# One S5 block with conditioning: from group 3 on, x is normalised in columns, with its token factors sent through memory

## The chip, the cores and the metric

The kernel runs on one core of one Trainium2 chip. The time is the device time of the kernel in microseconds (us), as the median of several runs. One more execution was recorded by the profiler; all rows shown below come from it.

## The reference, cut to what matters

```python
def _ln(x):                                    # over the last axis, the 256 features
    return (x - x.mean(-1)) * rsqrt(x.var(-1) + 1e-05)

mod = t @ Wm + bm                              # (16, 6*256), one row for a sequence
shift_a, scale_a, gate_a, shift_ff, scale_ff, gate_ff = split(mod, 6)
y_mod = _ln(y) * (1 + scale_a[:, None]) + shift_a[:, None]
a_y = _s5(y_mod, ...)       # Bu = y_mod @ B_bar.T (64 complex); scan over the 256 tokens; 2 Re(xs @ C) + D_diag * y_mod
y = y + gate_a[:, None] * a_y
scale_c, shift_c = split(t @ Wc + bc, 2)
y_norm = _ln(y) * (1 + scale_c[:, None]) + shift_c[:, None]
y_mod = y_norm * (1 + scale_ff[:, None]) + shift_ff[:, None]
h = gelu(y_mod @ W1 + b1)                      # 256 -> 1024
return y + gate_ff[:, None] * (h @ W2 + b2)    # 1024 -> 256
```

The input x is 16 sequences of 256 tokens with 256 features, all float32. A layer norm needs, for each token, a factor (rstd) and an offset (-mean * rstd).

## The kernel before

The 16 sequences go in 8 groups of two (`SEQ`, `NG`). A group has 512 tokens. The residual y is kept in columns: features on the partitions (two blocks of 128, `ND`), tokens along the row, as y[P, group, 2, 512]. Every matmul has columns as its moving operand, and every float32 product is made of three passes over rounded high and low parts (`split_product`, lines 1089 to 1092), so for each product an operand is split on ScalarE (high part) and VectorE (low part).

x comes in twice: once in rows (tokens on the partitions, tile `xs`, 5 buffers for groups, `XR`), for the mean and variance of a token, and once in columns straight into y. One group passes these operations, and each belongs to one engine:

- VectorE `stats_of_x` (line 488) takes mean and variance of the rows; GpSimd `rstd_of_x` (342) makes the factors and `normalise_x` (357) writes the normalised rows xn; TensorE `turn_x` (1126) transposes xn into `ps_p` with 4 transposes a sequence (line 1135); ScalarE `high_u` (898) and VectorE `low_u` (512) apply scale_a and split into uh and ul; ScalarE `make_skip` (908) makes the term D_diag * y_mod from the same transposed values in `ps_p`; VectorE `add_skip` (521) adds it to y.
- TensorE `sum_drive` (1140) multiplies by B. Then come the rotation, the scan and the rotation back (`swap_drive`, `rotate_cos`, `rotate_sin`, `make_drive`, `scan`, `swap_scanned`, `back_cos`, `back_sin`, `make_state`, `high_state`, `low_state`), TensorE `sum_states` (1153), and VectorE `make_y1` (595).
- `turn_y1` (1167) transposes y to rows, `stats_of_y1` (605) and `rstd_of_y1` (367) make the factors of the second norm, ScalarE `normalise_y1` (939) writes yn, `turn_yn` (1179) turns it back, `make_v`, `high_v`, `low_v` scale and split it.
- The feed-forward part runs over 8 slices f of 128 hidden features: TensorE `f1` (1095), ScalarE `gelu` (885, twice: once plain, once rounded), VectorE `low_h` (637), TensorE `f2` (1110); then VectorE `make_out` (647), with b2 added by GpSimd in `add_last_bias` (383), and the stores on SyncE.

Nothing is scheduled at run time. Each engine has its own list of operations, written out by hand, and waits on semaphores. After a prologue there is one loop over stages k from 3 on; a stage handles the x side of group k, the second norm of group k-1, and the feed-forward part of group k-2. The loops stand at lines 468 (GpSimd), 849 (VectorE), 1064 (ScalarE) and 1320 (TensorE). SyncE issues all loads first (lines 312 to 329) and then the stores in order (330).

Of the kernel before, what the change touches and what calls it, by code (L numbers as in the profile page):

```python
# [11 lines left out]
P = 128  # L12
# [18 lines left out]

def cond_seq_kernel(nc, pk_in, bt_in, cab_in, wall_in, xr_in, xt_in, w1_in, w2_in, out):

# [12 lines left out]
    HS = 4  # L46
    XR = 5
    N_CHUNK = 4
# [9 lines left out]
    with ExitStack() as ctx:  # L58
# [57 lines left out]
        neg_a, neg_b = sb("neg_a", [P, NT]), sb("neg_b", [P, NT])  # L116
        rstd_a, rstd_b = sb("rstd_a", [P, NT]), sb("rstd_b", [P, NT])
        off_b = sb("off_b", [P, NT])
        xn = sb("xn", [P, NT, D])
        yn = sb("yn", [P, NT, D])  # L120
        uh, ul = sb("uh", [P, ND, GT], F32R), sb("ul", [P, ND, GT], F32R)
# [218 lines left out]
        def _(pool):  # L340
            @of_unit
            def rstd_of_x(u):
                if u < SEQ:
                    pool.wait_ge(var_a_made, u + 1)
                    pool.tensor_tensor(rstd_a[:, tiles(u)], var_a[:, tiles(u)], minus_half[:, tiles(u)], ALU.pow)\
                        .then_inc(rstd_a_made, 1)
                    return
                pool.wait_ge(stats_a_made, seqs(u))
                if u == SEQ:
                    pool.wait_ge(xn_made, TS * SEQ)  # L350
                pool.tensor_tensor(var_a[:, :], mv_a[:, :, 1], ln_eps[:, :], ALU.add).then_inc(var_a_made, 1)
# [13 lines left out]

            @of_unit
# [100 lines left out]
            normalise_x(2, 0)  # L467
            for k in range(3, NG + 4):
                add_last_bias(k - 4, 1)
                normalise_x(k - 1, 1)  # L470
                rstd_of_y1(k - 1)
                rstd_of_x(k + 1)
                add_last_bias(k - 3, 0)
                normalise_x(k, 0)

        @block.vector
        def _(dve):
# [33 lines left out]
            @of_group  # L511
            def low_u(g, i):
                s = SEQ * g + i
                dve.wait_ge(u_high, s + 1)
                for d in range(ND):
                    dve.scalar_tensor_tensor(out=ul[:, d, slot(s)], in0=bank(ps_p, s, d), scalar=of(mod, SCALE_A + d, s),  # L516
                                             in1=uh[:, d, slot(s)].bitcast(F32), op0=ALU.mult, op1=ALU.subtract)\
                       .then_inc(u_low, 1)

            @of_group  # L520
            def add_skip(g, i):
                s = SEQ * g + i
                if i == 0:
                    dve.wait_ge(xt_loaded[g], 16)
                dve.wait_ge(e_made, s + 1)
                dve.tensor_tensor(y[:, g, :, slot(s)], y[:, g, :, slot(s)], skip[:, :, slot(s)], ALU.add).then_inc(ex_made, 1)
# [320 lines left out]
            stats_of_y1(1, 1)  # L847
            add_skip(2, 0)
            for k in range(3, NG + 3):
                stats_of_x(k, 0)  # L850
                low_h(k - 3, 4)
                rotate_cos(k - 1, 1)
                rotate_sin(k)
                make_drive(k)
                stats_of_x(k, 1)
                scan(k)
                low_h(k - 3, 5)
                low_h(k - 3, 6)
                back_cos(k)
                back_sin(k)  # L860
                make_state(k)
                high_state(k)
# [4 lines left out]
                low_h(k - 3, 7)  # L867
                make_y1(k - 1, 0)
                make_out(k - 3)
                make_y1(k - 1, 1)  # L870
                low_h(k - 2, 0)
                low_u(k, 0)
                low_h(k - 2, 1)
                low_h(k - 2, 2)
                low_u(k, 1)
                rotate_cos(k, 0)
                stats_of_y1(k - 1, 0)
                stats_of_y1(k - 1, 1)
                low_h(k - 2, 3)
                add_skip(k, 0)  # L880

        @block.scalar
        def _(act):
# [12 lines left out]
            def high_u(g, i):  # L896
                s = SEQ * g + i
                if s == 0:
                    act.wait_ge(scale_made, 1)
                act.wait_ge(xn_turned, s + 1)  # L900
                if g >= 1:
                    act.wait_ge(bu_summed, s + 1 - SEQ)
                for d in range(ND):
                    last = act.activation(uh[:, d, slot(s)], bank(ps_p, s, d), ACT.Copy, scale=of(mod, SCALE_A + d, s))  # L904
                last.then_inc(u_high, 1)
# [156 lines left out]
            make_v(1, 0)  # L1062
            make_v(1, 1)
            for k in range(3, NG + 3):
                high_v(k - 2, 0)
                high_v(k - 2, 1)
                gelu(k - 3, 7)
                gelu(k - 2, 0)
                gelu(k - 2, 1)
                high_u(k, 0)  # L1070
                gelu(k - 2, 2)
                make_skip(k, 0)
                high_u(k, 1)
                gelu(k - 2, 3)
                make_skip(k, 1)
                swap_drive(k, 0)
                gelu(k - 2, 4)
                swap_drive(k, 1)
                normalise_y1(k - 1, 0)
                gelu(k - 2, 5)  # L1080
                normalise_y1(k - 1, 1)
                gelu(k - 2, 6)
                swap_scanned(k + 1)
                make_v(k - 1, 0)
                make_v(k - 1, 1)

        @block.tensor
        def _(pe):
# [225 lines left out]
            f2(0, 5)  # L1314
            f2(0, 6)
            sum_states(2, 0)
            sum_states(2, 1)
            f1(1, 0)
            f2(0, 7)
            for k in range(3, NG + 2):  # L1320
                f1(k - 2, 1)
                turn_x(k, 0)
                f1(k - 2, 2)
                turn_y1(k - 1, 0)
                turn_y1(k - 1, 1)
                f2(k - 2, 0)
                turn_x(k, 1)
                f1(k - 2, 3)
                sum_drive(k, 0)
                f1(k - 2, 4)  # L1330
                f2(k - 2, 1)
                sum_drive(k, 1)
                f1(k - 2, 5)
                f2(k - 2, 2)
                f1(k - 2, 6)
                turn_yn(k - 1, 0)
                f2(k - 2, 3)
# [53 lines left out]
```

## Time and profile before

| what | value |
|---|---|
| median of 3 runs | 258.06 us (258.03 to 258.39) |
| the profiled execution, its own time | 258.85 us |
| its span, first to last instruction | 257.0 us |
| TensorE busy | 249.7 us, 97% |
| VectorE busy | 195.2 us, 76% |
| ScalarE busy | 182.8 us, 71% |
| GpSimd busy | 97.7 us, 38% |
| mean granted TensorE clock | 0.986 |

The shares of the page are means over a prologue of some 60 us, five full stages and a tail. Busy time of an instruction includes the part in which it overlaps the next one on its engine, so the pace of an engine is read from the starts of its instructions in the timeline, and the busy time of a stage from the windows.

### The profile page before, as it was taken

To read this page: it belongs to the slowest core of one execution; us is meant where nothing else is said; L and a number is where in the kernel's file an instruction comes from. 1 tells how busy PE (TensorE), PEld (TensorE's weight loads), DVE (VectorE), ACT (ScalarE), POOL (GpSimd) and SP (SyncE) were. 2 spreads that over 40 slices of the span, in tenths; PEclk is the share of its full clock that TensorE was granted. 3 is DMA by queue.
4 is the path that set the end of the run, shared out by engine and by line. 5 is a ranking of instruction groups with operands and counts; after the bars stand their busy time and mean duration, and the time that the engine had idled before them with its cause. 6 is when DMAs were issued, how large, how long until landed. Compare 5 with 4: busy or idle time off the path is not lost.

```text
span 257.0 us, 3909 instructions
## 1 busy us (share of the span) xinstructions
PE 249.7 (97%) x1268; PEld 206.8 (80%) x1268; DVE 195.2 (76%) x464; ACT 182.8 (71%) x344; POOL 97.7 (38%) x139
## 2 busy tenths in 40 slices
PE   6899999999999999999999999999999999999994
PEld 5878676888888888888888888888888888888882
DVE  4799999899877995799759976998678966335222
ACT  2389998698678965899289947895689746745530
POOL 4227319135902592059403870359018004500000
PEclk9869999999999999999999999999999999999999
DMA  6999900600020002000010002000200020002002
GB/s 199 418 401 397 358 11 0 234 16 0 3 82 0 3 1 82 0 4 0 33 49 3 0 0 85 1 0 0 84 0 0 0 82 3 1 0 84 0 0 82
DMA packets 9331, 17.44 MB, mean 68 GB/s; under 512 B 864, under 2 KB 5088, under 8 KB 9184
## 3 DMA queue, kind: packets, MB, share of 16 engines
q1 hardware_dynamic: 8880, 16.78, 17.8%
q10 hardware_dynamic: 432, 0.43, 0.5%
q8 instruction: 10, 0.16, 0.3%
q14 instruction: 9, 0.07, 0.1%
HBM read 13.01 MB, written 4.19 MB: 67 GB/s over the span
## 4 chain that ended last, share of the span: by engine, by line
PE 81%; DVE 9%; issue 5%; POOL 2%; DMA 1%; ACT 1%; DVEq 0%; POOLq 0%; ACTq 0%
PE ps_ff L1090 12%; PE ps_ff L1092 11%; PE ps_ff L1091 11%; PE ps_h L1090 11%; PE ps_h L1092 11%; PE ps_h L1091 11%; PE ps_q L1184 2%; PE ps_q L1174 2%; PE ps_p L1090 2%; PE ps_p L1092 2%; PE ps_p L1091 2%; PE ps_p L1135 2%; DMA pk<-in_pk 1%; DVE y L600 1%; DVE stats_a L492 1%
## 5 line engine op out<-in xcount | busy, mean ns | idle before, releaser
L891 ACT ACTIVATE h<-ps_h,pk 128x512 f32<-128x512 f32 x64 | 44.3, 692 | 47.3 <-PE ps_h L1092 46.6
L639 DVE TENSOR_TENSOR hl<-h,hh 128x512 fp32r<-128x512 f32 x64 | 43.4, 689 | 17.3 <-ACT hh L892 17.3
L1090 PE MATMUL ps_ff<-hh,w2l 128*128 128x512 f32 x128 | 52.1, 407 | 0.2 <-DVE hl L639 0.2
L1090 PE MATMUL ps_h<-vh,w1l 128*128 128x512 f32 x128 | 51.7, 404 | 0.1
L1092 PE MATMUL ps_h<-vh,w1h 128*128 128x512 f32 x128 | 50.3, 393 | 0.0
L1092 PE MATMUL ps_ff<-hh,w2h 128*128 128x512 f32 x128 | 50.2, 392 | 0.0
L1091 PE MATMUL ps_h<-vl,w1h 128*128 128x512 f32 x128 | 50.0, 391 | 0.0
L1091 PE MATMUL ps_ff<-hl,w2h 128*128 128x512 f32 x128 | 49.9, 389 | 0.0
L892 ACT ACTIVATE hh<-ps_h,pk 128x512 fp32r<-128x512 f32 x64 | 44.2, 691 | 0.0
L374 POOL TENSOR_TENSOR var_b<-mv_b,ln_eps 128x4 f32<-128x4 f32 x7 | 3.5, 499 | 85.0 <-DVE mv_b L614 85.0
L1092 PEld LDWEIGHTS ps_h<-vh,w1h 128*128 128x128 f32 x128 | 24.1, 188 | 5.6
L1092 PEld LDWEIGHTS ps_ff<-hh,w2h 128*128 128x128 f32 x128 | 24.0, 188 | 5.6
L1090 PEld LDWEIGHTS ps_ff<-hh,w2l 128*128 128x128 f32 x128 | 24.1, 188 | 4.9 <-issue 0.6
L1090 PEld LDWEIGHTS ps_h<-vh,w1l 128*128 128x128 f32 x128 | 24.0, 188 | 4.9 <-DVE vl L633 0.6
L1091 PEld LDWEIGHTS ps_ff<-hl,w2h 128*128 128x128 f32 x128 | 24.1, 188 | 4.5
L1091 PEld LDWEIGHTS ps_h<-vl,w1h 128*128 128x128 f32 x128 | 24.1, 188 | 3.9
L363 POOL TENSOR_SCALAR xn<-xs,neg_a,rstd_a 128x256 f32<-128x256 f32 x28 | 26.7, 960 | 0.2
L389 POOL TENSOR_SCALAR y<-y,gate_b 128x256 f32<-128x256 f32 x32 | 25.6, 812 | 0.0
L643 DVE SCALAR_TENSOR_TENSOR y<-ps_ff,mod,y 128x256 f32<-128x256 f32 x32 | 13.3, 477 | 15.3 <-PE ps_ff L1092 15.3
L516 DVE SCALAR_TENSOR_TENSOR ul<-ps_p,mod,uh 128x256 fp32r<-128x256 f32 x32 | 14.0, 478 | 11.4 <-ACT uh L904 11.4
L904 ACT ACTIVATE uh<-ps_p,mod 128x256 fp32r<-128x256 f32 x32 | 13.4, 473 | 9.1 <-PE ps_p L1135 9.1
L958 ACT ACTIVATE v<-ps_q,shift_v,scale_v 128x256 f32<-128x256 f32 x32 | 15.7, 564 | 1.6 <-PE ps_q L1184 1.5
(162 smaller groups left out, 462.1 us busy)
## 6 DMA issues: line engine op xcount, KB each, us to landing
y<-in_xt SPq DMA_DIRECT2D x8, 512.0 KB, 11.1
xs<-in_xr SPq DMA_DIRECT2D x7, 512.0 KB, 12.2
out_y<-y SPq DMA_DIRECT2D x14, 256.0 KB, 2.5
wall<-in_wall SPq DMA_DIRECT2D x1, 1280.0 KB, 12.0
w<-in_w SPq DMA_DIRECT2D x2, 512.0 KB, 10.2
y<-in_w SPq DMA_DIRECT2D x2, 512.0 KB, 13.5
wall<-in_wall SPq DMA_DIRECT2D x3, 256.0 KB, 6.8
xs<-in_xr SPq DMA_DIRECT2D x2, 256.0 KB, 4.5
```

What stands on the lines that cost most here:

```text
L363: pool.tensor_scalar(xn[:, t, :], x_rows(s, j), neg_a[:, t:t + 1], rstd_a[:, t:t + 1], ALU.add, ALU.mult).then_inc(xn_made, 1)
L389: last = pool.tensor_scalar(y_cols(s, d), y_cols(s, d), of(gate_b2, d, s), 1.0, ALU.add, ALU.mult)
L516: dve.scalar_tensor_tensor(out=ul[:, d, slot(s)], in0=bank(ps_p, s, d), scalar=of(mod, SCALE_A + d, s), in1=uh[:, d, slot(s)].bitcast(F32) ...
L639: dve.tensor_tensor(hl[:, f % HS, :], h[:, f % HS, :], hh[:, f % HS, :].bitcast(F32), ALU.subtract)\
L643: return dve.scalar_tensor_tensor(out=y_cols(s, d), in0=ps_ff[:, d, slot(s)], scalar=of(mod, GATE_F + d, s), in1=y_cols(s, d), op0=ALU.mul ...
L891: act.activation(h[:, f % HS, :], ps_h[:, f % 2, :], ACT.Gelu_apprx_tanh, bias=vec(V_B1 + f))
L892: act.activation(hh[:, f % HS, :], ps_h[:, f % 2, :], ACT.Gelu_apprx_tanh, bias=vec(V_B1 + f))\
L904: last = act.activation(uh[:, d, slot(s)], bank(ps_p, s, d), ACT.Copy, scale=of(mod, SCALE_A + d, s))
L958: last = act.activation(v[:, d, slot(s)], bank(ps_q, s, d), ACT.Identity, scale=of(scale_v, d, s), bias=of(shift_v, d, s))
L1090: pe.matmul(dst, wl, ah, start=start, stop=False)
L1091: pe.matmul(dst, wh, al, start=False, stop=False)
L1092: return pe.matmul(dst, wh, ah, start=False, stop=stop)
```

## The change

From group 3 on (`G0 = 3`) xn is no longer written in rows. GpSimd makes the factors and the offsets of the group's 512 tokens in one tile `terms_a[128, 2, 4]`. SyncE writes them to a small tensor `terms` in memory, laid out token after token, so that each 4-byte value is a piece of its own (1024 pieces for a group), waits for that write, and reads them back to all 128 partitions as `spread[128, 2, 512]`. VectorE then normalises the columns that already lie in y, with two whole-group instructions into `xc` (the memory of xn). `high_u` and `low_u` read xc and not `ps_p`. The skip term moves from ScalarE (`make_skip`) to GpSimd (`lay_skip`). `turn_x` is gone for these groups. `XR` is 4. The lists of all four engines from stage 3 on are written in a new order.

```diff
+            def spread_terms(g):                                   # SyncE
+                sp.wait_ge(off_a_made, g - G0 + 1)
+                sp.dma_start(terms[g - G0].rearrange("v t p -> p v t"), terms_a[:, :, :],
+                             allow_slow_non_contiguous=True).then_inc(terms_out, 16)
+                sp.wait_ge(terms_out, 16 * (g - G0 + 1))
+                if g > G0:
+                    sp.wait_ge(xc_made, g - G0)
+                sp.dma_start(spread[:, :, :], terms[g - G0].rearrange("v t p -> v (t p)").partition_broadcast(P))\
+                  .then_inc(terms_spread, 16)
-            for s in range(NB - SEQ):
-                sp.wait_ge(out_made, s + 1)
-                sp.dma_start(out[s // SEQ, :, :, slot(s)], y[:, s // SEQ, :, slot(s)]).then_inc(stored, 16)
+            for g in range(NG - 1):
+                if g + G0 < NG:
+                    spread_terms(g + G0)
+                store(SEQ * g)
+                store(SEQ * g + 1)
...
+                if g > G0:                                         # GpSimd, rstd_of_x
+                    pool.wait_ge(terms_out, 16 * (g - G0))
                 pool.tensor_tensor(rstd_a[:, :], var_a[:, :], minus_half[:, :], ALU.pow).then_inc(rstd_a_made, 1)
+                if g >= G0:
+                    pool.wait_ge(rstd_a_made, u + 1)
+                    pool.tensor_tensor(off_a[:, :], neg_a[:, :], rstd_a[:, :], ALU.mult).then_inc(off_a_made, 1)
...
+            def lay_skip(g, i):                                    # GpSimd
+                s = SEQ * g + i
+                pool.wait_ge(xc_made, g - G0 + 1)
+                pool.wait_ge(ex_made, s + 1 - SEQ)
+                for d in range(ND):
+                    last = pool.tensor_scalar(skip[:, d, slot(s)], xc[:, d, slot(s)], of(skip_scale, d, s),
+                                              of(skip_shift, d, s), ALU.mult, ALU.add)
...
-            for k in range(3, NG + 4):
-                add_last_bias(k - 4, 1)
-                normalise_x(k - 1, 1)
-                rstd_of_y1(k - 1)
+            normalise_x(2, 1)
+            rstd_of_y1(2)
+            add_last_bias(0, 0)
+            add_last_bias(0, 1)
+            for k in range(3, NG + 2):
+                add_last_bias(k - 2, 0)
                 rstd_of_x(k + 1)
-                add_last_bias(k - 3, 0)
-                normalise_x(k, 0)
+                rstd_of_y1(k)
+                lay_skip(k, 0)
+                lay_skip(k, 1)
+                add_last_bias(k - 2, 1)
...
+            def scale_x(g):                                        # VectorE
+                dve.wait_ge(xt_loaded[g], 16)
+                dve.wait_ge(terms_spread, 16 * (g - G0 + 1))
...
+                dve.tensor_tensor(xc[:, :, :], y[:, g], over_features(0), ALU.mult).then_inc(xc_scaled, 1)
+            def centre_x(g):
+                dve.wait_ge(xc_scaled, g - G0 + 1)
+                dve.tensor_tensor(xc[:, :, :], xc[:, :, :], over_features(1), ALU.add).then_inc(xc_made, 1)
```

VectorE's list for a stage k is now: stats_of_x(k, 0), (k, 1), rotate_sin(k), rotate_cos(k-1, 1), make_drive(k), scan(k), back_cos(k), low_h(k-3, 5), (6), back_sin(k), make_state(k), low_h(k-3, 7), high_state(k), low_state(k), low_v(k-2, 0), (1), add_skip(k-1, 1), make_y1(k-1, 0), (1), **scale_x(k)**, make_out(k-3), low_h(k-2, 0), **centre_x(k)**, stats_of_y1(k-1, 0), (1), low_u(k, 0), (1), low_h(k-2, 1), (2), rotate_cos(k, 0), low_h(k-2, 3), add_skip(k, 0), low_h(k-2, 4). (rotate_sin, make_drive, scan, the rotation back and the state work on group k-1 in stage k: their argument counts the two single sequences of group 0.)

TensorE's list for a stage k is now:

```python
f2(k - 3, 6); f2(k - 3, 7); sum_states(k - 1, 0); sum_states(k - 1, 1); f1(k - 2, 0); f1(k - 2, 1)
turn_y1(k - 1, 0); turn_y1(k - 1, 1); f1(k - 2, 2); f1(k - 2, 3); f2(k - 2, 0); f1(k - 2, 4); f1(k - 2, 5)
sum_drive(k, 0); sum_drive(k, 1); f2(k - 2, 1); turn_yn(k - 1, 0); f1(k - 2, 6); f2(k - 2, 2); f2(k - 2, 3)
f1(k - 2, 7); turn_yn(k - 1, 1); f2(k - 2, 4); f2(k - 2, 5)
```

## Rows read from the trace of the kernel before

**Rows 1.** The page, parts 1 and 4: busy time, and the chain.

```profile
PE 249.7 (97%) x1268; PEld 206.8 (80%) x1268; DVE 195.2 (76%) x464; ACT 182.8 (71%) x344; POOL 97.7 (38%) x139
...
PE 81%; DVE 9%; issue 5%; POOL 2%; DMA 1%; ACT 1%; DVEq 0%; POOLq 0%; ACTq 0%
```

**Rows 2.** Window of a stage: length; busy of PE, PEld, DVE, ACT, POOL; clock, DMA, GB/s.

```profile
131.20:158.70 27.50, 27.50 (x146) 23.21 (x145) 22.84 (x51) 21.11 (x41) 12.85 (x15) 1.00 0.06 20
```

**Rows 3.** Timeline of TensorE, one stage: start, us, line, operation, count.

```profile
131.75 0.60 PE L1135 MATMUL ps_p<-ident,xn 128*128 128x128 f32 x4
132.11 0.48 PE L1090 MATMUL ps_h<-vh,w1l 128*128 128x512 f32 x1
132.43 0.40 PE L1091 MATMUL ps_h<-vl,w1h 128*128 128x512 f32 x1
...
135.66 0.39 PE L1090 MATMUL ps_ff<-hh,w2l 128*128 128x512 f32 x1
...
137.04 0.28 PE L1090 MATMUL ps_p<-uh,btl 128*128 128x256 f32 x1
...
137.74 0.40 PE L1090 MATMUL ps_h<-vh,w1l 128*128 128x512 f32 x1
...
159.27 0.60 PE L1135 MATMUL ps_p<-ident,xn 128*128 128x128 f32 x4
```

**Rows 4.** Timeline of VectorE, the same stage.

```profile
130.70 1.28 DVE L639 TENSOR_TENSOR hl<-h,hh 128x512 fp32r<-128x512 f32 x2
133.26 0.88 DVE L516 SCALAR_TENSOR_TENSOR ul<-ps_p,mod,uh 128x256 fp32r<-128x256 f32 x2 [1.28 <-ACT uh L904]
...
134.88 0.75 DVE L609 BATCH_NORM_STATS2 stats_b<-ps_q 128x6 f32<-128x256 f32 x2
...
136.76 0.66 DVE L639 TENSOR_TENSOR hl<-h,hh 128x512 fp32r<-128x512 f32 x1
...
153.30 1.66 DVE L643 SCALAR_TENSOR_TENSOR y<-ps_ff,mod,y 128x256 f32<-128x256 f32 x4 [1.54 <-PE ps_ff L1092]
```

**Rows 5.** Timeline of GpSimd, the same stage.

```profile
136.93 0.55 POOL L374 TENSOR_TENSOR var_b<-mv_b,ln_eps 128x4 f32<-128x4 f32 x1 [11.67 <-DVE mv_b L614]
...
139.31 0.29 POOL L380 TENSOR_TENSOR off_b<-neg_b,rstd_b 128x4 f32<-128x4 f32 x1
142.35 1.02 POOL L351 TENSOR_TENSOR var_a<-mv_a,ln_eps 128x4 f32<-128x4 f32 x1 [2.75 <-DVE mv_a L497]
...
144.14 1.36 POOL L354 TENSOR_TENSOR rstd_a<-var_a,minus_half 128x4 f32<-128x4 f32 x1
145.50 1.63 POOL L389 TENSOR_SCALAR y<-y,gate_b 128x256 f32<-128x256 f32 x2
147.12 2.71 POOL L363 TENSOR_SCALAR xn<-xs,neg_a,rstd_a 128x256 f32<-128x256 f32 x2
149.82 1.88 POOL L389 TENSOR_SCALAR y<-y,gate_b 128x256 f32<-128x256 f32 x2
151.69 1.08 POOL L363 TENSOR_SCALAR xn<-xs,neg_a,rstd_a 128x256 f32<-128x256 f32 x2
```

**Rows 6.** DMA queues: packets, MB, share of 16 engines' span; issues: KB, us to landing.

```profile
q1 hardware_dynamic: 8880, 16.78, 17.8%
q10 hardware_dynamic: 432, 0.43, 0.5%
...
out_y<-y SPq DMA_DIRECT2D x14, 256.0 KB, 2.5
...
out_y<-y SPq DMA_DIRECT2D x4, 128.0 KB, 2.0
```

**Rows 7.** DMA issues between 30 and 110 us.

```profile
xs<-in_xr SPq DMA_DIRECT2D x1, 512.0 KB, 4.1
```

**Rows 8.** Timelines of VectorE and TensorE where stage 3 begins.

```profile
55.40 0.25 DVE L614 BATCH_NORM_AGGREGATE mv_b<-stats_b 128x2 f32<-128x6 f32 x2
...
65.66 0.39 PE L1090 MATMUL ps_ff<-hh,w2l 128*128 128x512 f32 x1
```

More of the change, by code:

```diff
@@ L29, with cond_seq_kernel @@
 SCALE_A, SHIFT_A, GATE_A, SHIFT_F, SCALE_F, GATE_F, SCALE_C, SHIFT_C = range(0, 16, 2)
-def cond_seq_kernel(nc, pk_in, bt_in, cab_in, wall_in, xr_in, xt_in, w1_in, w2_in, out):
+def cond_seq_kernel(nc, pk_in, bt_in, cab_in, wall_in, xr_in, xt_in, w1_in, w2_in, terms, out):
     NB, L, D = 16, 256, 256
@@ L116, in cond_seq_kernel @@
         neg_a, neg_b = sb("neg_a", [P, NT]), sb("neg_b", [P, NT])
[L117 removed]
+        terms_a = sb("terms_a", [P, 2, NT])
+        rstd_a, off_a = terms_a[:, 0, :], terms_a[:, 1, :]
+        rstd_b = sb("rstd_b", [P, NT])
+        spread = sb("spread", [P, 2, GT])
         off_b = sb("off_b", [P, NT])
         xn = sb("xn", [P, NT, D])
+        xc = xn[:, :, :].rearrange("p (d q) c -> p d (q c)", d=ND)
         yn = sb("yn", [P, NT, D])
@@ L310, in load_w2, with store @@
                 sp.dma_start(w2[:, half], w2_in[:, half]).then_inc(w2_loaded[i], 16)
+            def spread_terms(g):
[7 more added lines that the diff above has]
+                  .then_inc(terms_spread, 16)
+            def store(s):
+                sp.wait_ge(out_made, s + 1)
+                sp.dma_start(out[s // SEQ, :, :, slot(s)], y[:, s // SEQ, :, slot(s)]).then_inc(stored, 16)
             load_rows(0, 0, 0, 1)
@@ L515, in low_u, with over_features @@
                 for d in range(ND):
-                    dve.scalar_tensor_tensor(out=ul[:, d, slot(s)], in0=bank(ps_p, s, d), scalar=of(mod, SCALE_A + d, s),
+                    u0 = bank(ps_p, s, d) if g < G0 else xc[:, d, slot(s)]
+                    dve.scalar_tensor_tensor(out=ul[:, d, slot(s)], in0=u0, scalar=of(mod, SCALE_A + d, s),
                                              in1=uh[:, d, slot(s)].bitcast(F32), op0=ALU.mult, op1=ALU.subtract)\
                        .then_inc(u_low, 1)
+            def over_features(v):
+                return spread[:, v, :].unsqueeze(1).to_broadcast([P, ND, GT])
+            @of_group
+            def scale_x(g):
+                dve.wait_ge(xt_loaded[g], 16)
+                dve.wait_ge(terms_spread, 16 * (g - G0 + 1))
+                if g == G0:
+                    dve.wait_ge(xn_turned, SEQ * G0)
+                else:
+                    dve.wait_ge(skip_laid, SEQ * (g - G0))
+                dve.tensor_tensor(xc[:, :, :], y[:, g], over_features(0), ALU.mult).then_inc(xc_scaled, 1)
+            @of_group
+            def centre_x(g):
+                dve.wait_ge(xc_scaled, g - G0 + 1)
+                dve.tensor_tensor(xc[:, :, :], xc[:, :, :], over_features(1), ALU.add).then_inc(xc_made, 1)
             @of_group
@@ L524, in add_skip @@
                     dve.wait_ge(xt_loaded[g], 16)
-                dve.wait_ge(e_made, s + 1)
+                if g < G0:
+                    dve.wait_ge(e_made, s + 1)
+                else:
+                    dve.wait_ge(skip_laid, s + 1 - SEQ * G0)
                 dve.tensor_tensor(y[:, g, :, slot(s)], y[:, g, :, slot(s)], skip[:, :, slot(s)], ALU.add).then_inc(ex_made, 1)
@@ L866, in _ @@
                 add_skip(k - 1, 1)
-                low_h(k - 3, 7)
                 make_y1(k - 1, 0)
+                make_y1(k - 1, 1)
+                scale_x(k)
                 make_out(k - 3)
-                make_y1(k - 1, 1)
                 low_h(k - 2, 0)
+                centre_x(k)
+                stats_of_y1(k - 1, 0)
+                stats_of_y1(k - 1, 1)
                 low_u(k, 0)
+                low_u(k, 1)
                 low_h(k - 2, 1)
                 low_h(k - 2, 2)
-                low_u(k, 1)
                 rotate_cos(k, 0)
-                stats_of_y1(k - 1, 0)
-                stats_of_y1(k - 1, 1)
                 low_h(k - 2, 3)
                 add_skip(k, 0)
+                low_h(k - 2, 4)
         @block.scalar
@@ L899, in high_u @@
                     act.wait_ge(scale_made, 1)
-                act.wait_ge(xn_turned, s + 1)
+                if g < G0:
+                    act.wait_ge(xn_turned, s + 1)
+                else:
+                    act.wait_ge(xc_made, g - G0 + 1)
                 if g >= 1:
@@ L903, in high_u @@
                 for d in range(ND):
-                    last = act.activation(uh[:, d, slot(s)], bank(ps_p, s, d), ACT.Copy, scale=of(mod, SCALE_A + d, s))
+                    u0 = bank(ps_p, s, d) if g < G0 else xc[:, d, slot(s)]
+                    last = act.activation(uh[:, d, slot(s)], u0, ACT.Copy, scale=of(mod, SCALE_A + d, s))
                 last.then_inc(u_high, 1)
@@ L1062, in _ @@
             make_v(1, 0)
-            make_v(1, 1)
-            for k in range(3, NG + 3):
+            gelu(0, 7)
+            for k in range(3, NG + 2):
+                make_v(k - 2, 1)
                 high_v(k - 2, 0)
                 high_v(k - 2, 1)
-                gelu(k - 3, 7)
                 gelu(k - 2, 0)
                 gelu(k - 2, 1)
+                gelu(k - 2, 2)
+                gelu(k - 2, 3)
                 high_u(k, 0)
-                gelu(k - 2, 2)
-                make_skip(k, 0)
                 high_u(k, 1)
-                gelu(k - 2, 3)
-                make_skip(k, 1)
+                gelu(k - 2, 4)
+                normalise_y1(k - 1, 0)
                 swap_drive(k, 0)
-                gelu(k - 2, 4)
                 swap_drive(k, 1)
-                normalise_y1(k - 1, 0)
+                normalise_y1(k - 1, 1)
                 gelu(k - 2, 5)
-                normalise_y1(k - 1, 1)
                 gelu(k - 2, 6)
                 swap_scanned(k + 1)
+                gelu(k - 2, 7)
                 make_v(k - 1, 0)
-                make_v(k - 1, 1)
         @block.tensor
@@ L1314, in _ @@
             f2(0, 5)
[L1315 to L1320, printed above, removed]
+            for k in range(3, NG + 3):
+                f2(k - 3, 6)
+                f2(k - 3, 7)
+                sum_states(k - 1, 0)
+                sum_states(k - 1, 1)
+                f1(k - 2, 0)
                 f1(k - 2, 1)
-                turn_x(k, 0)
-                f1(k - 2, 2)
                 turn_y1(k - 1, 0)
                 turn_y1(k - 1, 1)
+                f1(k - 2, 2)
+                f1(k - 2, 3)
                 f2(k - 2, 0)
-                turn_x(k, 1)
-                f1(k - 2, 3)
+                f1(k - 2, 4)
+                f1(k - 2, 5)
                 sum_drive(k, 0)
-                f1(k - 2, 4)
+                sum_drive(k, 1)
                 f2(k - 2, 1)
-                sum_drive(k, 1)
-                f1(k - 2, 5)
+                turn_yn(k - 1, 0)
+                f1(k - 2, 6)
                 f2(k - 2, 2)
-                f1(k - 2, 6)
-                turn_yn(k - 1, 0)
                 f2(k - 2, 3)
```

34 lines of the change are left out of this document (22 added, 12 removed).

## The prediction

> **What bounds the kernel now.** I read the page first (busy shares, chain), then the windows of single stages, then the timelines of the engines in one stage, and last the DMA issues. TensorE is busy 97% of the span and carries 81% of the chain [rows 1]. The shares are means, so the stage decides: in a window of one stage (27.50 us) TensorE is busy for all 27.50 us at full clock, VectorE 22.84, ScalarE 21.11, GpSimd 12.85 [rows 2]; the three stages beside it read the same within 0.03 us. The second sequence's transposes of x start at 131.75 and again at 159.27, so a stage is 27.5 us [rows 3]. TensorE sets the pace; the others wait for it, VectorE 4.66 us a stage (27.50 - 22.84), of it 1.54 before `make_out` and 1.28 before one `low_u` [rows 4].
>
> **What leaves TensorE.** Four transposes start at 131.75 and the next matmul at 132.11: 0.36 us. That matmul's successor starts 0.32 later, at 132.43 [rows 3], where 512-column matmuls otherwise start 1.38 / 6 = 0.23 apart (135.66 to 137.04, six of them): 0.09 more. So 0.45 a sequence, 0.90 a group. Groups 3 to 7 are freed: 5 x 0.90 = 4.5 us, and a stage goes from 27.5 to 26.6. Nothing is added to TensorE. Against the profiled execution: 258.85 - 4.5 = 254.35 (span 257.0 to 252.5); that execution is 0.79 above the median, so 258.06 - 4.5 = 253.6 is what the same sum gives in the runs. This is the gain if no other engine becomes late.
>
> **What comes to VectorE.** `scale_x` and `centre_x`, 1024 columns each. Two `low_h` of 512 columns take 1.28 together [rows 4]; one instruction spares one start, so 1.2 each, 2.4 a stage. Bounds: 1.0 to 1.5, since GpSimd may slow it. 22.84 + 2.4 = 25.2, and small gaps between dependent instructions (some 0.3) make 25.5 of 26.6. It fits with 1.1 to spare. `low_u` reads the SBUF where it read PSUM: I cost it at nothing, +-0.1. Two new waits on VectorE: `add_skip(k, 0)` on GpSimd's `lay_skip`, and `scale_x` on the terms.
>
> **ScalarE and GpSimd.** ScalarE loses `make_skip` (21.11 - 2.2) and is no bound. GpSimd changes four `normalise_x` instructions for four of `lay_skip`, same shape, and adds the offset: 0.29, like off_b [rows 5]. The skip must be ready some 3.9 us after the second norm's statistics (two `low_u` of 0.79, three `low_h` of 0.60, one rotation 0.4 between). GpSimd needs 2.67 for `rstd_of_y1` (136.93 to 139.60) and 1.1 to 2.7 for the first `lay_skip` [rows 5], 3.8 to 5.4: a wait of 0 to 1.5, middle 0.6, inside the 1.1. Behind the waiting `add_skip` stands `low_h(k-2, 4)`, and then the next stage's statistics.
>
> **The new round.** The terms make a loop from one stage to the next, and it decides. Call X the end of `stats_of_y1(k-1, 1)`. From X GpSimd does, in its list's order: `rstd_of_y1` 2.7; two `lay_skip` at 1.9 (mean of 2.71 and 1.08); two `add_last_bias` at 1.75 (1.63, 1.88); `rstd_of_x` 3.1 (142.35 to 145.50), and the offset 0.3 [rows 5]. Sum 13.4; I take 13.1, as part of it falls beside VectorE work that doesn't touch it. Then the trip, L: write, wait on SyncE, read back. Then VectorE to the next X: `scale_x` 1.2, `make_out` 1.6, `low_h` 0.6, `centre_x` 1.2, two `stats_of_y1` 1.88 (134.88 to 136.76) [rows 4]: 6.5. The round is 19.6 + L. It hides behind TensorE's 26.6 while L stays under 7.0. If L is longer, every stage is longer by the rest. Nothing else stands ahead of it on SyncE: the two stores of the stage before are out by then; only in stage 3 do late loads stand before it, and they are through in time.
>
> L from both sides: the stores of 256 KB land in 2.5 us and those of 128 KB in 2.0 [rows 6], so a store of no bytes takes about 1.5. The write has 1024 pieces, 64 for each of 16 DMA engines. Low end for one piece: 432 packets of 1.0 KB took 0.5% of 16 x 257 us, 48 ns each; 8880 of 1.9 KB took 17.8%, 82 ns each [rows 6]; a line through both leaves about 10 ns for a packet without bytes, 64 x 10 = 0.6. High end: 8 more pieces of 1 KB an engine cost 0.5 us, 62 ns each, 64 x 62 = 4.0. I take 25 ns, 1.6 us, nearer the low end, because a piece carries nothing. Write 3.1 (2.1 to 5.5). The read is 512 KB: 4.1 for a load of that size with others behind it [rows 7]; 2.5 + 2 x 0.5 = 3.5 by the stores; I take 3.7 (3.3 to 4.1). Semaphore steps 0.2. L = 7.0, ends 5.6 and 9.8.
>
> No trace here shows a 4-byte piece. The Trainium skill (DMA: Bandwidth & Descriptors, section Measured) gives a floor of about 10.5 ns a packet for 64-packet transfers; by that the write would be 2.2, L 6.1, and the whole gain would stand, an estimate of 253.6 from that page.
>
> **Stage 3 as the first round.** Its X before is 55.65 [rows 8]. GpSimd then does `rstd_of_y1`, three `add_last_bias` and `rstd_of_x` with the offset: 2.3 + 5.1 + 3.3 puts the terms at 66.3, so stage 3's own X comes at 66.3 + L + 6.5 = 72.8 + L. TensorE's stage 3 begins with `f2(0, 6)` at 65.66 [rows 8]; before `sum_drive(3, 0)` stand nine slices of 1.38, two `sum_states` of 0.70 (137.04 to 137.74, [rows 3]) and 0.9 of `turn_y1`: 14.7 later, 80.4, less 0.8 for `low_u`: X must be there by 79.6. So L up to 6.8 costs nothing; beyond it each us of L costs 1 us here and 1 us in each of the four rounds after.
>
> Time = 253.6 + (L - 6.8) + 4 (L - 7.0), where positive. At 7.0: 0.2, and I add 1.0 for rounds, since `lay_skip`, the new order of `gelu` and the trip each sit within a few tenths of their limits: 254.8.
>
> **Rivals.** (1) *The trip is late.* One 4-byte piece costs 45 to 60 ns, L is 8.3 to 9.3, and VectorE stands before `scale_x`. At 9.0: 253.6 + 2.2 + 8.0 = 263.8; at 8.3: 253.6 + 1.5 + 5.2 = 260.3. It decides from L = 7.9 (253.6 + 1.1 + 3.6 = 258.3), a piece of 39 ns. For it: no packet in the trace is both small and cheap by itself, the 10 ns is an extrapolation, and all pieces go to the same 4 KB. Against it: 62 ns is the price of packets with 1 KB in them. The Trainium skill (DMA: Bandwidth & Descriptors, Specifications and Rules for kernel authors) speaks for this rival: below 512 B a DMA does read-modify-write, and a strided last dimension becomes one descriptor for each element.
>
> (2) *VectorE becomes the bound.* 25.5 plus a wait for the skip of 1.5 to 2.0 (GpSimd at its slow end of 2.7 for a `lay_skip`): 27.0 to 27.5 a stage, so 5 x 0 to 0.5 of the 4.5 us are left: 255.6 to 258.1. For it: GpSimd instructions beside VectorE take up to 2.5 times as long (2.71 against 1.08 [rows 5]). Against: VectorE idles 1.1 anyway.
>
> (3) *The whole gain*, 253.6: pieces at 10 ns. It belongs to the forecast's own range.
>
> **Chances and range.** Forecast (TensorE sets the pace, within 253.2 to 257.4): 0.5. Rival 1: 0.39. Rival 2: 0.11, half of it over 257.5. What a measurement can tell from no change is 0.2%, 0.5 us. Faster than 257.5: 0.5 + 0.05 = 0.55. Within 0.2%: 0.07 (half of rival 2, and L near 7.9). Slower: 0.38. The range for 8 in 10 goes from 253.2 to 263.2, where L is 8.9 (253.6 + 2.1 + 7.6); beyond lie the longer trips up to 9.8 (267.8).
>
> **What would show it.** Right: windows of a stage near 26.6 with TensorE busy in all of it; VectorE's busy time near 25.3 a stage; waits before `scale_x` of a few tenths at most after stage 3; the write landing in 3.1 and the read in 3.7. Rival 1: VectorE waits for `spread` by a DMA in every stage, TensorE idles or VectorE sits on the chain, stages of 27.5 or more, and the write lands in over 4 us. Rival 2: waits of over 1 us at `add_skip` on skip, with `scale_x` not waiting. Wrong altogether would be TensorE idle before `sum_states` or `turn_yn`: then the new order, not the terms, is at fault.

## The result and the profile after

The changed kernel takes 287.63 us (286.72 to 288.27, 4 runs) against 258.04 us before: ratio 1.1133, 95% interval 1.1097 to 1.1168. It is 29.6 us slower. The prediction said 254.8 us, with 263.2 as the upper end of its range: wrong in sign and far outside. The profiled execution of the changed kernel took 286.72 us, with a span of 284.9.

The page of the changed kernel, parts 1 and 4:

```profile
PE 254.8 (89%) x1228; PEld 207.9 (73%) x1228; DVE 204.7 (72%) x474; ACT 175.4 (62%) x324; POOL 91.1 (32%) x144
...
issue 41%; PE 24%; POOL 22%; DVE 7%; DMA 4%; ACT 1%; DVEq 0%; POOLq 0%; ACTq 0%
```

Against [rows 1], TensorE is no longer the chain: it held 81% and holds 24%. GpSimd has 22% and "issue" 41%; this is time for which the page found no releaser. The chain alone doesn't say what it is (the kernel of experiment one below, where VectorE waits for the terms only once, has the same 41%), so the waits have to. The longest waits of two engines and of SyncE's queue (waited for: us in total, times, longest):

```profile
DVE xn L582 <- issue: 30.7, 5, 10.0
...
PE ps_ff L1167 <- DVE hl L711: 21.7, 6, 8.1
```

```profile
SPq L333 <- DMA terms<-terms_a: 50.1, 5, 10.6
```

Line 582 is `scale_x`; it waits five times, once a group, 30.7 us in all. The view names no releaser, but it is the read of `spread`: the first is issued at 75.68 and lands 3.7 us later, at 79.38, and `scale_x` starts at 79.44. Line 333 issues that read; before it SyncE waits 50.1 us for the five writes of the terms. The DMA issues (KB, median us to landing), and SyncE's queue and VectorE in order of time:

```profile
spread<-terms SPq DMA_DIRECT2D x5, 512.0 KB, 3.4
...
terms<-terms_a SPq DMA_DIRECT2D x5, 4.0 KB, 10.5
```

```profile
66.05 0.38 SPq L328 DMA_DIRECT2D terms<-terms_a  x1
75.68 0.33 SPq L333 DMA_DIRECT2D spread<-terms  x1
...
97.31 0.38 SPq L328 DMA_DIRECT2D terms<-terms_a  x1
107.73 0.33 SPq L333 DMA_DIRECT2D spread<-terms  x1
...
195.18 0.38 SPq L328 DMA_DIRECT2D terms<-terms_a  x1
206.25 0.33 SPq L333 DMA_DIRECT2D spread<-terms  x1
```

```profile
79.44 1.22 DVE L582 TENSOR_TENSOR xn<-y,spread 128x1024 f32<-128x1024 f32 x1 [9.97 <-issue]
...
111.19 1.22 DVE L582 TENSOR_TENSOR xn<-y,spread 128x1024 f32<-128x1024 f32 x1 [4.90 <-issue]
...
209.59 1.23 DVE L582 TENSOR_TENSOR xn<-y,spread 128x1024 f32<-128x1024 f32 x1 [5.57 <-issue]
```

The trip from the issue of the write to `scale_x` is 13.4 us the first time (66.05 to 79.44) and 13.9 to 14.4 after it. A write of 4 KB lands in 10.5 us (9.6 to 11.1), a read of 512 KB in 3.4. From one `scale_x` to the next write go 17.6 to 19.1 us (79.44 to 97.31: 17.9), so a round is 31.75 us (79.44 to 111.19), and the four of them 130.15.

What the write does in these 9.6 us is seen in windows of its first execution (length; busy of PE, PEld, DVE, ACT, POOL; clock; share of the 16 DMA engines; GB/s):

```profile
66.50:67.00 0.50, 0.50 (x5) 0.42 (x4) 0.50 (x2) 0.00 (x0) 0.00 (x0) 1.00 0.02 0
67.00:67.50 0.50, 0.50 (x6) 0.50 (x6) 0.50 (x2) 0.00 (x0) 0.00 (x0) 1.00 0.84 39
67.50:68.00 0.50, 0.50 (x6) 0.50 (x5) 0.47 (x2) 0.00 (x0) 0.00 (x0) 1.00 0.16 1
68.00:70.00 2.00, 2.00 (x12) 1.69 (x11) 1.47 (x4) 0.15 (x1) 0.00 (x0) 1.00 0.01 0
70.00:72.00 2.00, 2.00 (x15) 1.73 (x14) 0.00 (x0) 1.86 (x4) 0.00 (x0) 1.00 0.00 0
```

The packets are through the DMA engines by 68: 0.5 us of the 16 engines' time, some 8 ns for each of an engine's 64 pieces. Then next to nothing moves for 7.7 us, until the landing releases SyncE at 75.68. The window from 72 to 74 reads 0.00 as well. So the packets themselves are cheap and their completion is late. The Trainium skill (DMA: Bandwidth & Descriptors, section Anatomy of one DMA — SWDGE (gpsimd) path) describes DMAs that GpSimd issues, with a fixed cost of about 2 us, most of it the receipt of the write in the target memory. This write is issued by SyncE. The trace agrees that the time lies behind the last packet, but the landing takes about five times those 2 us (9.6 to 11.1).

Two whole rounds, from one `scale_x` to the next, in windows like that of [rows 2]:

```profile
79.44:111.19 31.75, 28.21 (x135) 23.68 (x136) 24.72 (x52) 17.96 (x34) 10.71 (x16) 0.89 0.11 34
111.19:144.27 33.08, 30.02 (x139) 24.57 (x137) 24.86 (x52) 19.88 (x37) 10.63 (x16) 0.90 0.11 33
```

TensorE is busy for 28.2 of 31.75 us, at a granted clock of 0.89. Both come from the stall. Its timeline after the first one:

```profile
82.98 0.76 PE L1167 MATMUL ps_ff<-hh,w2l 128*128 128x512 f32 x1 [8.12 <-DVE hl L711]
83.54 0.63 PE L1168 MATMUL ps_ff<-hl,w2h 128*128 128x512 f32 x1
83.97 0.63 PE L1169 MATMUL ps_ff<-hh,w2h 128*128 128x512 f32 x1
```

Idle for 8.12 us, then matmuls of 512 columns start 0.43 apart and not 0.23 [rows 3], until 86.9. The granted clock of that stretch is 0.51: the lower of its two levels, 1.2 and not 2.4 GHz. Some of the lost time hides as busy time, so the busy share of 89% understates how much TensorE lacks.

In the first round that stretch is 3.9 us long. In the second it is 6.4, and there it makes the round itself longer (windows; then VectorE and GpSimd in these two rounds):

```profile
82.98:86.88 3.90, 3.90 (x10) 3.09 (x10) 3.83 (x12) 1.70 (x4) 0.87 (x3) 0.51 0.34 115
114.74:121.11 6.37, 6.37 (x15) 4.99 (x16) 5.56 (x15) 2.58 (x6) 3.26 (x6) 0.52 0.20 68
```

```profile
89.89 0.48 DVE L609 SCALAR_TENSOR_TENSOR rot_c<-ps_p,bd,cos_t 128x256 f32<-128x256 f32 x1 [1.28 <-PE ps_p L1169]
122.72 0.48 DVE L609 SCALAR_TENSOR_TENSOR rot_c<-ps_p,bd,cos_t 128x256 f32<-128x256 f32 x1 [2.35 <-PE ps_p L1169]
```

```profile
94.42 0.55 POOL L381 TENSOR_TENSOR var_a<-mv_a,ln_eps 128x4 f32<-128x4 f32 x1 [0.32 <-DVE mv_a L547]
127.38 0.55 POOL L381 TENSOR_TENSOR var_a<-mv_a,ln_eps 128x4 f32<-128x4 f32 x1 [1.60 <-DVE mv_a L547]
```

From its restart to `sum_drive(k, 0)` TensorE has the same 18 matmuls in every round: they take 6.0 and 5.8 us in the first and third round and 7.1 in the second and fourth. `rotate_cos(k, 0)` waits for `sum_drive(k, 0)`; behind it on VectorE stand the next group's statistics, and GpSimd's `rstd_of_x` waits for those. So the part of the round without the trip is 17.9 and 17.6 us in the first and third round and 19.1 in the second and fourth.

### The profile page after: what moved, and what is told of

Its sections match the earlier page's. It is cut to its first block, busy times and chain, and to the rows that moved or that the text cites. A ratio compares the mean times of both kernels' runs of the same rounds, so it can differ in the third digit from the quotient of the medians.

```text
span 284.9 us, 3827 instructions
## 1 busy us (share of the span) xinstructions
PE 254.8 (89%) x1228; PEld 207.9 (73%) x1228; DVE 204.7 (72%) x474; ACT 175.4 (62%) x324; POOL 91.1 (32%) x144
## 4 chain that ended last, share of the span: by engine, by line
issue 41%; PE 24%; POOL 22%; DVE 7%; DMA 4%; ACT 1%; DVEq 0%; POOLq 0%; ACTq 0%
POOL y L435 6%; PE ps_ff L1167 4%; PE ps_ff L1169 4%; PE ps_ff L1168 4%; POOL skip L408 4%; PE ps_h L1167 3%; PE ps_h L1169 3%; PE ps_h L1168 3%; DMA terms<-terms_a 3%; POOL terms_a L387 3%; POOL rstd_b L424 2%; POOL xn L399 2%; POOL terms_a L390 2%; POOL var_a L381 1%; DMA pk<-in_pk 1%
## 5 line engine op out<-in xcount | busy, mean ns | idle before, releaser
L1167 PE MATMUL ps_ff<-hh,w2l 128*128 128x512 f32 x128 | 53.7, 420 | 21.7 <-DVE hl L711 21.7
L1167 PE MATMUL ps_h<-vh,w1l 128*128 128x512 f32 x128 | 54.1, 423 | 0.1
L1169 PE MATMUL ps_ff<-hh,w2h 128*128 128x512 f32 x128 | 52.6, 411 | 0.0
L1168 PE MATMUL ps_h<-vl,w1h 128*128 128x512 f32 x128 | 52.2, 408 | 0.0
L1168 PE MATMUL ps_ff<-hl,w2h 128*128 128x512 f32 x128 | 52.2, 408 | 0.0
L1167 PEld LDWEIGHTS ps_ff<-hh,w2l 128*128 128x128 f32 x128 | 25.2, 197 | 28.7 <-DVE y L715 23.5
L1167 PEld LDWEIGHTS ps_h<-vh,w1l 128*128 128x128 f32 x128 | 25.7, 201 | 6.6 <-DVE vl L705 0.6
L1168 PEld LDWEIGHTS ps_h<-vl,w1h 128*128 128x128 f32 x128 | 25.5, 199 | 5.0
L582 DVE TENSOR_TENSOR xn<-y,spread 128x1024 f32<-128x1024 f32 x5 | 6.1, 1225 | 30.7 <-issue 30.7
L435 POOL TENSOR_SCALAR y<-y,gate_b 128x256 f32<-128x256 f32 x32 | 23.3, 743 | 0.0
L983 ACT ACTIVATE uh<-xn,mod 128x256 fp32r<-128x256 f32 x20 | 8.5, 496 | 20.1 <-DVE xn L587 20.1
L672 DVE SCALAR_TENSOR_TENSOR y<-ps_p,mod,y 128x256 f32<-128x256 f32 x32 | 13.3, 476 | 3.5 <-PE ps_p L1169 3.4
## 6 DMA issues: line engine op xcount, KB each, us to landing
wall<-in_wall SPq DMA_DIRECT2D x1, 1280.0 KB, 10.5
```

The source lines that it names most:

```text
L435: last = pool.tensor_scalar(y_cols(s, d), y_cols(s, d), of(gate_b2, d, s), 1.0, ALU.add, ALU.mult)
L672: last = dve.scalar_tensor_tensor(out=y_cols(s, d), in0=bank(ps_p, s, d), scalar=of(mod, GATE_A + d, s), in1=y_cols(s, d), op0=ALU.mult, o ...
L1167: pe.matmul(dst, wl, ah, start=start, stop=False)
L1168: pe.matmul(dst, wh, al, start=False, stop=False)
L1169: return pe.matmul(dst, wh, ah, start=False, stop=stop)
```

## Experiments

**One: pieces of 32 bytes.**

```diff
-                sp.dma_start(terms[g - G0].rearrange("v t p -> p v t"), terms_a[:, :, :],
-                             allow_slow_non_contiguous=True).then_inc(terms_out, 16)
+                sp.dma_start(terms[g - G0], terms_a[:, :, :]).then_inc(terms_out, 16)     # terms is (5, P, 2, 4)
...
+                # VectorE reads spread as "(p v t) -> v t p": with a step of 8 values
```

> The 1024 values of a group go out as 128 pieces of 32 bytes (a partition's 8 values together), are read back in that order, and VectorE reads them with a step of 8 values. Theory A (what is slow is the landing of 1024 separate small writes): the write lands in 2 to 3 us instead of 9.6 to 11.1, the read in 3.4 as before, the trip from the offset to scale_x is about 5.5, under the 7.0 that hides; stages 26.6, time 253.5 to 255. Rival B (any write to memory that is waited for lands late here, however it is cut): the write lands in about 10 us again and the time stays at 285 to 288. Rival C (the new order of the lists, not the trip): the write is short, scale_x does not wait for spread, and the time is still over 262.

Measured: 261.59 us, ratio 1.0103 (1.0042 to 1.0164). Its DMA issues, the instructions that read `spread` (count, ns min/median/max, first and last start), and a window of one stage:

```profile
spread<-terms SPq DMA_DIRECT2D x5, 512.0 KB, 3.7
terms<-terms_a SPq DMA_DIRECT2D x5, 4.0 KB, 1.4
```

```profile
L585 DVE TENSOR_TENSOR xn<-y,spread x5: 2171/2234/2242, 73.1 to 184.4; 128x1024 f32<-128x1024 f32 x5
L590 DVE TENSOR_TENSOR xn<-xn,spread x5: 2009/2176/2191, 77.4 to 188.7; 128x1024 f32<-128x1024 f32 x5
```

```profile
104.99:132.48 27.49, 27.28 (x139) 22.49 (x137) 26.58 (x53) 19.53 (x37) 11.73 (x16) 1.00 0.12 39
```

The same 4 KB, waited for in the same way, land in 1.4 us (the first, behind loads, in 3.1). Rival B falls: 26 of the 29.6 us are gone with the 4-byte pieces. The time isn't 254, though. With a step of 8 values (32 bytes) in one operand, each of the two instructions takes 2.2 us and not 1.22, VectorE is busy 26.58 of 27.49, and it became the bound of the stage: a new cost that the experiment brought itself, some 0.9 us a stage. The rest of the distance is stage 3, where VectorE waits 3.5 us before `scale_x` and TensorE stands 2.65, since the first trip runs behind loads; after that `scale_x` waits in no stage.

**Two: the terms one stage ahead, in 4-byte pieces.**

```diff
+            stats_of_x(3, 0)                              # VectorE, before the loop
+            stats_of_x(3, 1)
...
-                stats_of_x(k, 0)
-                stats_of_x(k, 1)
+                stats_of_x(k + 1, 0)
+                stats_of_x(k + 1, 1)
...
-                rstd_of_x(k + 1)                          # GpSimd; rstd_of_x(4) goes before its loop
+                rstd_of_x(k + 2)
```

> 4-byte pieces as in the changed kernel, but statistics, factors and offsets of x are made one stage ahead (for group k+1 in stage k), so the trip has a stage more. Theory A (the loop from one stage's statistics through GpSimd and the trip to scale_x): the write still lands in some 10 us, but VectorE no longer waits before scale_x; stages 26.6, time 253.5 to 255.5. Rival C (the new order is at fault): over 262 although nothing waits for the terms.

Measured: 259.28 us, ratio 1.0049 (1.0021 to 1.0076). A stage, and what idled TensorE in stage 3:

```profile
104.38:131.04 26.66, 26.66 (x139) 22.51 (x138) 24.87 (x53) 19.47 (x37) 12.56 (x16) 1.00 0.16 40
```

```profile
65.12 0.50 PE L1173 MATMUL ps_ff<-hh,w2l 128*128 128x512 f32 x1 [2.21 <-DVE hl L715]
79.30 0.47 PE L1173 MATMUL ps_ff<-hh,w2l 128*128 128x512 f32 x1 [1.86 <-DVE hl L715]
```

SyncE's queue, the second write and its read:

```profile
79.17 0.61 SPq L328 DMA_DIRECT2D terms<-terms_a  x1
90.58 0.33 SPq L333 DMA_DIRECT2D spread<-terms  x1
```

From the issue of a write to the issue of its read still go 11.2 to 12.9 us, and VectorE waits for a trip only the first time (GpSimd too waits once, 6.6 us for the first write): stages are 26.66 us, TensorE busy throughout. So the slow landing alone costs nothing; its place in the loop does. And the new order works at 26.6: rival C falls for the stages. The full gain isn't there because of stage 3: 2.21 us before `f2(0, 5)`, since VectorE now does two groups' statistics before `low_h(0, 5)`, and 1.86 more, since the first trip, behind 1.5 MB of loads, landed late (VectorE stood 3.45 us before `scale_x`). The kernel is still 0.5% slower than the one before.

**What makes the write land late.** Six kernels carry the values in pieces of 32 bytes, as in the first experiment, and beside them write 4-byte pieces to a tensor that nobody reads; SyncE waits for both. They differ in that extra write alone:

```diff
+                sp.dma_start(scat[g - G0].rearrange("v t p z -> p v t z")[:, :, :, 0], terms_a[:, :, :],
+                             allow_slow_non_contiguous=True).then_inc(terms_out, 16)   # scat (5, 2, 4, P, z)
                 sp.dma_start(terms[g - G0], terms_a[:, :, :]).then_inc(terms_out, 16)
-                sp.wait_ge(terms_out, 16 * (g - G0 + 1))
+                sp.wait_ge(terms_out, 32 * (g - G0 + 1))
```

z is 16, 8, 4 or 2 values: pieces 64, 32, 16 or 8 bytes apart. The half kernel writes `terms_a[:, 0, :]` densely, the last one `terms_a[:, 0, 0:1]`.

> The values used go out in pieces of 32 bytes as in the first kernel; beside them 512 pieces of 4 bytes (the factors alone) are written to a tensor that nobody reads, and SyncE waits for both. If the landing grows with the number of small pieces (Theory A), this write lands in 5.5 to 6.5 us, the trip is about 10, rounds are 28 to 29, time 262 to 266. If it is a fixed price of any write with 4-byte pieces, it stays at 10 us and the time at about 286.

> As the half kernel, but with all 1024 pieces of 4 bytes, each 64 bytes from the next in memory. If what costs is that many pieces fall in the same few lines of memory, the write lands in 2.5 to 5 us and the time is 254 to 260. If each small piece costs by itself wherever it goes, the write stays at about 10 us and the time at 285 to 289.

> As the kernel with pieces 64 bytes apart, now 8 bytes apart: 8 pieces in 64 bytes. If pieces of one stretch of 64 bytes land one after another (16 of them took about 10 us, one 2.6, so about 0.5 us for each further one), this write lands in 5.5 to 6.5 us. If only touching neighbours conflict, it lands in about 2.6.

> Pieces 16 bytes apart, 4 in 64 bytes: 4 to 4.5 us by the same rule, 2.6 if only touching neighbours conflict.

> Pieces 32 bytes apart, 2 in 64 bytes: about 3.1 us by the same rule. If the stretch that counts is 32 bytes and not 64, it lands in 2.6 like the one at 64.

> As the kernels that add a write of 4-byte pieces nobody reads, with only 128 of them, side by side (16 in each 64 bytes, 8 such stretches). If pieces of one stretch land one after another and stretches side by side, it lands in about 10 us like 1024 and 512 pieces. If the number of pieces sets the time, it lands in 2.5 us.

| pieces | apart, bytes | in 64 bytes | landing of the extra write, us (min, median, max) | time, us |
|---|---|---|---|---|
| 1024 (the changed kernel's own write) | 4 | 16 | 9.6, 10.5, 11.1 | 287.63 |
| 1024 | 8 | 8 | 4.6, 4.7, 4.8 | 270.00 |
| 1024 | 16 | 4 | 3.2, 3.5, 3.6 | 262.82 |
| 1024 | 32 | 2 | 2.8, 2.9, 3.0 | 261.87 |
| 1024 | 64 | 1 | 2.6, 2.6, 2.7 | 263.50 |
| 512 | 4 | 16 | 7.4, 10.3, 11.2 | 295.90 |
| 128 | 4 | 16 | 6.0, 6.3, 6.8 | 288.35 |

The times of the lower six rows hold the 2 us a stage of the stepped operand as well, and each of the six ran only once, so the landing, five times in each trace, is what is compared. The lines of three of them, half, 64 bytes apart and the dense 128:

```profile
scat<-terms_a SPq DMA_DIRECT2D x5, 2.0 KB, 10.3
```

```profile
scat<-terms_a SPq DMA_DIRECT2D x5, 4.0 KB, 2.6
```

```profile
scat<-terms_a SPq DMA_DIRECT2D x5, 0.5 KB, 6.3
...
terms<-terms_a SPq DMA_DIRECT2D x5, 4.0 KB, 8.4
```

Theory A in the form in which it went into these runs (the number of small pieces) is wrong. The same 1024 pieces land in 2.6 us when each has 64 bytes to itself, and half as many, packed, land in 10.3. What costs is packing: how many separate small writes fall close together in memory. That pieces touch isn't enough (those of 32 bytes in experiment one touch as well, two in 64 bytes, and land in 1.4). From 1 to 8 in 64 bytes each further one adds 0.3 us (2.6, 2.9, 3.5, 4.7); the step to 16 adds more (10.5), where 7 would follow. The number isn't without effect either: 128 packed pieces need 6.3, not 10. That write also delays the 32-byte one behind it on the queue: it lands in 8.4 us, where it took 1.4 alone. The forecasts missed in size: 4.7 for 5.5 to 6.5 at 8 bytes, 3.5 for 4 to 4.5 at 16, and for the packed 128 both rules (10 by the stretches alone, 2.5 by the number). Which stretch counts, 32 or 64 bytes or more, and whether it matters that neighbours come from different DMA engines, these runs don't settle; nor do they show what happens in the memory.

**Three: a version to keep.** Pieces of 32 bytes, the terms one stage ahead, and ScalarE puts them into token order (`XR` is 3 here and not 4):

```diff
+            def sort_terms(g):                            # ScalarE, after high_v(k - 2, 1) in stage k
+                act.wait_ge(terms_spread, 16 * (g - G0 + 1))
...
+                for v in range(2):
+                    act.activation(spread_c[:, v, :].rearrange("q (t p) -> q t p", t=NT), by_value[:, v], ACT.Copy)\
+                        .then_inc(terms_sorted, 1)
...
+                if g + 1 == NG - 1:                       # SyncE: the first trip ahead of the last loads
+                    spread_terms(G0)
```

> A version meant to be kept: pieces of 32 bytes (write lands in 1.4 us), statistics and terms one stage ahead, the first trip issued ahead of the last loads of x, and ScalarE, which lost make_skip, copies the terms as they were read into token order, so that VectorE reads them without a step. Theory: with the trip hidden and VectorE's two instructions back at 1.22 us, stages are 26.65 as in the early kernel and nothing stalls in stage 3: 253.5 to 254.5. If the first trip or ScalarE's copy (about 2 us a stage) is late in stage 3, some 1 to 3 us more; if ScalarE becomes the bound, stages of 27 or more and no gain.

Measured: 256.98 us, ratio 0.9962 (0.9933 to 0.999), span 254.7. TensorE's only stall in stage 3, and the copies:

```profile
65.47 0.51 PE L1187 MATMUL ps_ff<-hh,w2l 128*128 128x512 f32 x1 [2.21 <-DVE hl L718]
```

```profile
L1002 ACT ACTIVATE spread_c<-spread x10: 1270/1294/1314, 69.3 to 175.9; 128x512 f32<-128x512 f32 x10
L589 DVE TENSOR_TENSOR xn<-y,spread_c x5: 1215/1215/1216, 72.6 to 179.1; 128x1024 f32<-128x1024 f32 x5
```

The stall for the first trip is gone, ScalarE has room for 2.6 us of copies, VectorE is back at 1.22. The 2.21 us before `f2(0, 5)` are left, and the expectation of 253.5 to 254.5 missed by them and a little more. The last kernel moves the statistics of group 4 behind that point, in stage 3 alone:

```diff
+                if k > 3:
+                    stats_of_x(k + 1, 0); stats_of_x(k + 1, 1)       # first in the stage, as before
...
+                if k == 3:
+                    stats_of_x(4, 0); stats_of_x(4, 1)               # after low_v(k - 2, 1)
```

> The sorted kernel with one thing moved: in stage 3 alone the statistics of group 4 come after low_v(1, 1) and not first, because TensorE stood 2.2 us there before f2(0, 5), behind two pairs of statistics on VectorE. If that stall is all that is left of the gain, the span falls from 254.7 to 252.5 and the time is some 2.2 below the sorted kernel's (253.6 by the sum of the prediction, 254.8 from its measured median). If the stall comes back behind the moved statistics (make_y1 or low_u of stage 3 late), it stays at 254.7.

Measured: 255.03 us (254.45 to 256.39), ratio 0.9885 (0.9862 to 0.9909), span 252.5. That is the lowest ratio of any kernel here, with an interval clear of 1. No wait of TensorE is listed in its stages. A stage of it, and two of its `scale_x`:

```profile
124.77:151.45 26.68, 26.68 (x137) 22.49 (x137) 24.84 (x53) 21.75 (x40) 12.55 (x16) 1.00 0.13 40
```

```profile
71.71 1.22 DVE L589 TENSOR_TENSOR xn<-y,spread_c 128x1024 f32<-128x1024 f32 x1
...
177.00 1.22 DVE L589 TENSOR_TENSOR xn<-y,spread_c 128x1024 f32<-128x1024 f32 x1
```

This kernel has every part of the change but a trip that VectorE waits for (ScalarE waits 0.8 us for the read once), so it is the measure for the loss. In the changed kernel the first `scale_x` starts 7.73 us later (79.44 against 71.71), the four rounds are 24.86 longer (130.15 against 177.00 - 71.71 = 105.29), and from the last `scale_x` to the end it takes 75.3 us against 75.5. The sum is 7.73 + 24.86 - 0.2 = 32.4: from 252.5 to 284.9, the whole difference of the spans.

## Why the prediction was wrong

- *What leaves TensorE, 4.5 us, stages of 26.6.* Right for a stage: 26.66 and 26.68. For the whole kernel it is near: 255.03 against 258.32 for the kernel before, run beside it, so 3.3 us of the 4.5 arrive. That the span of the last kernel is 252.5, just where the sum put it, is partly luck: 257.0, from which the sum started, belongs to an execution 0.8 us above its kernel's median, and 252.5 to the fastest of six, 0.6 below theirs. Where the missing 1.2 us are isn't known.
- *What comes to VectorE, 2 x 1.2.* Right: 1.22 each; VectorE is busy 24.84 a stage, a little under the 25.2 to 25.5 that was said.
- *Skip on GpSimd.* No wait of consequence, so rival 2 didn't occur: none in the changed kernel, one of 0.5 us in the last one. The cost was too low where the stages run at full pace. The four instructions of both `lay_skip`, put at 3.8 us, take 2.2 to 3.6 in the stalled rounds, and 3.5 to 5.7 in the last kernel.
- *The round.* That there is a loop, and that the trip lies in it, was right. Without the trip it was put at 19.6 and measured 17.6 to 19.1. What stands between the statistics of y1 and the write was right in one round of four only: there it is GpSimd's list, as the prediction had it (11.1 us, put at 13.1). In the other three GpSimd waits 0.3, 1.6 and 1.6 us for the statistics of x on VectorE, which had itself waited 1.3 to 2.4 us for TensorE. The formula has no term for that.
- *L, the step that failed.* The term that was mis-sized is the write. I put it at 3.1, with 2.1 and 5.5 as ends; it took 9.6 to 11.1, and L was 13.4 to 14.4 in place of 7.0 (ends 5.6 and 9.8). Nothing hides what is over 7.0, and so VectorE stood before `scale_x` in every stage. The read was right: 3.7 said, 3.4 measured. The prediction's own formula with the measured trips, 253.6 + (13.4 - 6.8) + 4 (14.1 - 7.0), gives 288.6 against 287.63. That it is so near is partly luck: its rounds are 1.2 us too long each (19.6 against 18.4 on average), and against that the kernel without the trip measured 255.03 and not 253.6, ran its own first rounds in 105.3 and not 106.4, and lost 7.73 and not 6.6 in stage 3.
- *Why the ends didn't hold it.* Both ends priced a packet's passage through a DMA engine, from rows on packets of 1.0 and 1.9 KB on average [rows 6]. On that passage the low end was good: 0.6 us said, 0.5 us of engine time measured. The 10.5 ns a packet that the prediction took from the Trainium skill (DMA: Bandwidth & Descriptors, section Measured) were measured there on loads issued by GpSimd; they fit the passage here (8 ns) and not the landing, which by them would have been 2.2 us and was 10.5. But no row of before has two small writes side by side in memory, and what such writes cost lies after the last packet, in the landing. The rival named it in half a sentence ("all pieces go to the same 4 KB") and then priced it by the piece all the same, so its upper end of 62 ns a piece stood below the 127 to 150 ns that the landing comes to ((9.6 - 1.5) / 64 and (11.1 - 1.5) / 64).
- *Sides.* The forecast had 0.5 and rival 1 0.39. A loop with a margin of nothing (7.0 against 7.0), a long unbounded side and a factor of five on every us beyond it was in truth lopsided; the upper end of the range had to go at least to the 267.8 worked out there, and the chances to the slow side. (The stated upper end, 253.6 + 2.1 + 7.6, adds up to 263.3.) Even 267.8 is 20 us short of 287.63.
- *Stage 3 as the first round.* Right in kind, and its start nearly to the point: the terms were put at 66.3 and the write is issued at 66.05. `scale_x` waited longest there (9.97 us), and in the version one stage ahead stage 3 alone kept 4.1 us of stalls.

## What to carry to other kernels

When a change puts a trip through memory into a loop between stages, write the loop down (who computes, how long the trip, who needs it), and if the trip isn't well below the slack, take it a stage ahead; that made an 11 us write free here in every stage but the first that used it. Order the values so that each write is a whole run and not single values packed side by side, and let an engine with slack put them in order after the read. Price a DMA by its landing, from a row with the same pattern of addresses; if there is none, the upper end is open and the range should say so.

## What the runs showed of the hardware

- Small writes packed side by side land late: 1024 pieces of 4 bytes in 10.5 us side by side, 4.7, 3.5, 2.9 and 2.6 us at 8, 16, 32 and 64 bytes apart; as 128 pieces of 32 bytes, 1.4 us. The DMA engines are busy for 0.5 of the first one's 9.6 us.
- A write of 512 bytes in 128 packed pieces lands in 6.3 us and holds up the completion of the next write on the queue to 8.4.
- 128 partitions reading the same 4 KB of memory (512 KB moved) take 3.3 to 3.7 us in the changed kernel, no more than an ordinary load of that size (4.1, [rows 7]).
- A float32 operand of VectorE read with a step of 32 bytes costs: 2.2 us and not 1.22 for 1024 columns. ScalarE isn't better at it: its copies with that step take 1.29 us for 512 columns, where its `gelu` of 512 columns takes 0.69. It had the time to spare.
- After each stall of the changed kernel (3.1 to 8.1 us) TensorE ran for 3.5 to 6.4 us at a granted clock of 0.51 to 0.57, most of it at the lower level; 512-column matmuls started 0.43 us apart there and 0.23 after it.
